# Attention queries packed two heads per column, with scores on their own half of TensorE's rows

## The chip, the cores and the metric

The kernel runs on all 8 cores of one Trainium2 chip. Each core takes one of two batches and a quarter of the output rows of the last layer. The metric is the device time of the slowest core, in microseconds.

## The reference

The input x is 2 x 1024 x 128. The layers are attention A, a routed layer, attention B, and the routed layer again, each on the normalised x and added to x; of the routed layer the kernel computes its closing layer norm. The edit touches attention A, which has 16 heads of width 8:

```python
q = heads(x @ Wq + bq); k = heads(x @ Wk + bk); v = heads(x @ Wv + bv)
scores = jnp.einsum('bhid,bhjd->bhij', q, k) / jnp.sqrt(jnp.float32(dk))
bias = rel_emb[:, rel_idx]                    # by i - j, 511 values per head
attn = jax.nn.softmax(scores + bias[None], axis=-1)
out = jnp.einsum('bhij,bhjd->bhid', attn, v)
```

The second attention (attention B) is causal, has 16 heads of width 8 and an output projection. It works on a core's own rows.

## The kernel before, in words

**Three parts per value.** q and k are cut into three bf16 parts each (cast, remain). Six products of parts make up one f32 product, so a head of width 8 fills 48 rows (ROWS, slots Q_SLOTS and K_SLOTS) of a contraction. Three further rows hold ones on k's side and the three parts of minus the row maximum on q's side (FULL_ROWS = 51), so the exponent comes out of the matmul with its maximum already taken off. A head has a half of 64 rows (TILE). k2 holds two heads in a column of 128 rows, one per half. q2 holds one head per column: its own half has values, the other half is zero, so that a matmul over all 128 rows gives one head's scores.

**Groups.** Heads go in 4 groups of 4, queries in 4 chunks of 256: 16 groups of work, n = 0 to 15, chunk c = n // 4. A group has two passes. The maximum pass has 16 scores of 128 queries by 512 keys (make_score, L628, on PE), whose maximum DVE takes (L1079, and L1086 where the bias has to be added from the tile hankel). POOL splits the maxima into parts, PE turns them (L635), ACT moves them, and they go through DRAM into q2 (turn_maxima, L466 and L471). The step pass has 16 steps (jb, r): for key block jb and row half r, two matmuls of 128 keys by 256 queries, for the heads p = 0 and 1 of that half (step, L648), into one of 3 ring banks. For key blocks near the start or the end of the bias range three matmuls of an identity by hankel_p (L655) add the bias. ACT takes the exponential (L877), and after both steps of a key block PE adds up the weighted values with 9 output columns for each of four heads side by side (weigh, L673, f32).

**Order.** program() writes out one order for all engines. A slot is one step with what is hung on it: one score of group n + 1 or n + 2, at times a piece of attention B, a turn, or the maxima of n + 1. The last 6 scores of n + 1 stand on slots 0 to 5 of group n and the first 10 of n + 2 on slots 6 to 15. Four PSUM banks take turns for scores and all other units. A score of group n waits for k and q of its group (rows_loaded), loaded once for groups 1 to 3 (load_k L435, load_q L442); group 0 is made on the chip (akrows, aqrows). In chunk c = 0 the bias touches 8 of 16 steps, in c = 1 it touches 4, later none.

**Transfers.** SP issues every transfer, in order. In the head: x and weights, the bias table, the ones and zeros that fill rows 48 to 63 of k_rows and q_rows in DRAM (L499, four transfers), the bias of group 0 (load_bias, L450), the stores of the k and q parts (L429), then k, q and bias of group 1, the rest of q, and the maxima of group 0. Behind these come k, q and bias of group 2 and the bias parts (load_bias_parts, L459) of 0 and 1, then those of group 3 after the maxima of group 1.

**Zeroing.** The zero halves of q2 are written by two DVE memsets for the columns of group 0 (L1221) and by two ACT copies for the others (zero_rest, L827).

Of the kernel before, what the change touches and what calls it, by code (L numbers as in the profile page):

```python
# [25 lines left out]
BF16 = mybir.dt.bfloat16  # L26
# [63 lines left out]
def score_units(n):  # L90
    if n < 2:

        return [("score", n, ib, h, kh) for kh in range(2) for h in range(GH) for ib in range(CB)]
    return [("score", n, ib, h, kh) for ib in range(CB) for h in range(GH) for kh in range(2)]
# [88 lines left out]
PROGRAM = program()  # L183
# [41 lines left out]
def layers(nc, x_in, wq, bq, wk, bk, wv, bv, rel, in_projT, out_projT, ln_g, ln_b, own_in, mask_in, out):  # L225
    with ExitStack() as ctx:
# [38 lines left out]
        q2 = sb("q2", [P, H, T], BF16)  # L265
# [56 lines left out]
        first_zeroed = sem("first_zeroed")  # L322
        rest_zeroed = sem("rest_zeroed")
# [77 lines left out]
        def _(sp):  # L401
# [61 lines left out]
            def turn_maxima(n):  # L463
# [6 lines left out]
                for r in range(2):  # L470
                    sp.dma_start(q2[64 * r + ROWS:64 * r + FULL_ROWS, GH * g + r:GH * (g + 1):2, W * c:W * (c + 1)],  # L471
# [35 lines left out]
            sp.wait_ge(ones_stored, 64)  # L507
# [31 lines left out]
        def _(pe):  # L539
# [73 lines left out]
            def make_score(unit):  # L613
# [4 lines left out]
                if n == 0 and ib == 0:  # L618
                    wait_taken(pe, ("akrows", h // 2, kh))
                    wait_taken(pe, ("aqrows",))  # L620
                    pe.wait_ge(first_zeroed, 2)
                elif 0 < n < GROUPS and unit == score_units(n)[0]:
                    pe.wait_ge(rows_loaded[g], 64)
                    pe.wait_ge(rest_zeroed, 2)
# [12 lines left out]
            def step(n, jb, r):  # L637
# [8 lines left out]
                for p in range(2):  # L646
                    dst = ring[s % RING][:, W * p:W * (p + 1)]
                    last = nc.tensor.matmul(dst, k2[:, 2 * g + p, P * jb:P * (jb + 1)],  # L648
                                            q2[:, GH * g + 2 * p + r, W * c:W * (c + 1)], start=True, stop=True)
                    if far:  # L650
                        if jb == NB - FAR + CB * c and r == 0 and p == 0:
                            pe.wait_ge(hankel_p_loaded[n % 2], 16 * loads_of(n))
                        first, blocks = far
                        for part in range(3):
                            last = nc.tensor.matmul(dst[:, 0:P * blocks], ident_b[:, :],  # L655
                                                    hankel_p[n % 2][:, 2 * p + r, part, P * first:P * (first + blocks)],
                                                    start=False, stop=True, skip_group_check=True)
                last.then_inc(score_made, 1)

# [139 lines left out]
            for item in PROGRAM:  # L799
                if item[0] == "step":  # L800
                    step(*item[1:])
# [4 lines left out]
                elif item[0] in make:  # L806
# [3 lines left out]
        def _(act):  # L810
# [11 lines left out]

            def zero_rest(r):

                other = slice(TILE * (1 - r), TILE * (2 - r))
# [625 lines left out]
```

## Time and profile before

| | us |
|---|---|
| median of 3 runs (394.33 to 402.57) | 395.18 |
| profiled execution: span of the slowest core | 394.3 |
| spans of the other cores | 384.1 to 390.7 |
| PE busy, 3316 matmuls | 334.0 |
| DVE busy | 259.7 |
| ACT busy | 227.0 |
| POOL busy | 78.6 |
| step matmuls L648 (512) | 109.5 |
| score matmuls L628 | 84.6 |
| weighted sums L673 (1024) | 81.6 |
| bias matmuls L655 (288) | 39.8 |

The span runs from the first to the last instruction of the slowest core, and the profiled execution's own time is that span with next to nothing around it: the lowest run is 394.33 us. Busy times are shares of that span; the engines work beside each other, so they do not add up. The head lasts until 49.75 us, when the first step starts; the steps last until 344 us, and the last chunk of attention B fills the rest. TensorE's clock is granted in full (2.4 GHz) for most of the span and in half (1.2 GHz) for parts of the first 67 us.

### The profile page before, as it was taken

What the parts mean: (1) busy time and instruction counts of PE and PEld (TensorE: products, weight loads), DVE (VectorE), ACT (ScalarE), POOL (GpSimd) and SP (SyncE); (2) the same over time, 40 slices, a digit from 0 to 9 for tenths busy, and PEclk for the clock granted to TensorE, in tenths of its full rate; (3) what the DMA queues carried; (4) which work ended last, traced back from release to release, by engine and by line L of the source; (5) the groups of instructions that cost most, each with busy time, mean ns of one, the idle gap of its engine ahead of it and who ended that gap; (6) DMA issues with size and microseconds to landing.
All of it is one profiled execution on the core that took longest, in us unless ns stands there. A gap on an engine that the chain in (4) does not pass through costs nothing.

```text
span 394.3 us, 8625 instructions; the slowest of 8 cores (384.1 to 394.3 us)
## 1 busy us (share of the span) xinstructions
PE 334.0 (85%) x3316; PEld 178.5 (45%) x3367; DVE 259.7 (66%) x646; ACT 227.0 (58%) x430; POOL 78.6 (20%) x175
## 2 busy tenths in 40 slices
PE   5872666989999998999997897999899599896882
PEld 2420423545555455555542443545454255444661
DVE  8784651656776897786679776787987323260873
ACT  8571041455564655677664675778567589604660
POOL 6531016040621123010114121011232100130001
PEclk9995686999999999999998998999999899999998
DMA  5686699495875956260000011000002100000000
GB/s 110 159 212 139 187 195 221 113 211 140 262 199 158 259 107 206 67 178 0 3 2 7 0 43 40 3 4 2 3 2 64 23 4 2 2 3 2 2 2 6
DMA packets 31321, 32.93 MB, mean 84 GB/s; under 512 B 2624, under 2 KB 25296, under 8 KB 31280
## 3 DMA queue, kind: packets, MB, share of 16 engines
q1 hardware_dynamic: 31280, 32.37, 32.6%
q8 instruction: 27, 0.44, 0.5%
q14 instruction: 14, 0.11, 0.1%
HBM read 27.15 MB, written 5.21 MB: 82 GB/s over the span
## 4 chain that ended last, share of the span: by engine, by line
PE 51%; DMA 14%; DVE 13%; SPq 8%; issue 6%; ACT 6%; POOL 1%; POOLq 0%; ACTq 0%; DVEq 0%
PE work L648 11%; PE work L673 10%; PE work L628 6%; DVE row_max L1079 5%; PE work L655 5%; PE work L752 4%; DMA m_rows<-mx_rows 4%; DMA k2b<-kb_rows 4%; PE work L789 4%; SPq L429 3%; SPq L478 3%; DMA hankel<-rel_f_rows 2%; PE work L764 2%; DMA k_rows<-parts 2%; PE work L742 2%
## 5 line engine op out<-in xcount | busy, mean ns | idle before, releaser
L877 ACT ACTIVATE probs<-work 128x512 f32<-128x512 f32 x256 | 146.1, 599 | 85.2 <-PE work L648 48.2
L1079 DVE TENSOR_REDUCE row_max<-work 128x1 f32<-128x512 f32 (+1 forms) x240 | 145.8, 633 | 60.8 <-PE work L628 47.1
L648 PE MATMUL work<-q,k 128*128 128x256 bf16 x512 | 109.5, 282 | 4.3 <-DMA q<-m_rows 2.7
L628 PE MATMUL work<-k,q 128*128 128x512 bf16 x215 | 84.6, 400 | 18.7 <-DMA q<-q_rows 7.2
L673 PE MATMUL work<-probs,v_aug 128*9 128x256 f32 x1024 | 81.6, 388 | 1.4 <-ACT probs L877 0.4
L648 PEld LDWEIGHTS work<-q,k 128*128 128x128 bf16 x512 | 42.0, 99 | 70.7 <-ACT probs L877 36.6
L1167 DVE TENSOR_REDUCE minus_bmax<-work 128x1 f32<-128x256 f32 (+3 forms) x32 | 26.0, 819 | 23.9 <-PE work L743 23.9
L655 PE MATMUL work<-hankel_p,ident_b 128*128 128x256 bf16 (+1 forms) x288 | 39.8, 257 | 0.0
L628 PEld LDWEIGHTS work<-k,q 128*128 128x128 bf16 x256 | 25.5, 100 | 31.6 <-issue 15.8
L1296 POOL TENSOR_TENSOR x<-x,att 128x64 f32<-128x64 f32 x16 | 5.1, 322 | 166.8 <-DVE att L1109 166.8
L1265 POOL TENSOR_TENSOR rstd<-var_eps,minus_half 128x2 f32<-128x2 f32 (+2 forms) x22 | 15.1, 688 | 93.8 <-DVE var_eps L1013 93.8
L1086 DVE CUSTOM_DVE_ANT_1 work<-work,hankel 128x512 f32<-128x512 f32 (+2 forms) x48 | 26.6, 561 | 9.5 <-DMA hankel<-rel_f_rows 8.7
L673 PEld LDWEIGHTS work<-probs,v_aug 128*9 128x9 f32 x1024 | 16.1, 88 | 33.9 <-issue 23.2
L655 PEld LDWEIGHTS work<-hankel_p,ident_b 128*128 128x128 bf16 x288 | 27.2, 99 | 4.8 <-issue 0.3
L947 ACT ACTIVATE xT<-work,minus_bmax 128x256 f32<-128x256 f32 (+3 forms) x16 | 12.7, 794 | 19.3 <-DVE minus_bmax L1167 17.9
L789 PE MATMUL work<-k2b 128*128 128x512 bf16 x68 | 17.8, 419 | 4.3 <-POOL k2b L1336 4.1
L742 PE MATMUL work<-k2b,q2b 128*128 128x512 bf16 (+1 forms) x41 | 13.1, 358 | 8.1 <-DMA k2b<-kb_rows 4.9
L947 ACT ACTIVATE xT_keys<-work,minus_bmax 128x256 f32<-128x256 f32 (+3 forms) x16 | 12.7, 794 | 4.5 <-DVE minus_bmax L1167 4.2
L752 PE MATMUL work<-ident,xT 128*128 128x128 f32 x80 | 11.7, 277 | 3.1 <-ACT xT_keys L947 1.8
L789 PEld LDWEIGHTS work<-k2b 128*128 128x128 bf16 x71 | 7.4, 106 | 13.9 <-POOL k2b L1336 4.1
L752 PE MATMUL work<-ident,xT_keys 128*128 128x128 f32 x80 | 11.5, 274 | 0.9 <-ACT xT L947 0.5
L752 PEld LDWEIGHTS work<-ident,xT 128*128 128x128 f32 x80 | 9.1, 141 | 5.5 <-ACT xT_keys L947 2.3
(146 smaller groups left out, 344.9 us busy)
## 6 DMA issues: line engine op xcount, KB each, us to landing
hankel_p<-rel_p_rows SPq DMA_DIRECT2D x8, 1536.0 KB, 10.7
hankel<-rel_f_rows SPq DMA_DIRECT2D x8, 1024.0 KB, 9.1
k<-k_rows SPq DMA_DIRECT2D x6, 256.0 KB, 4.6
q<-q_rows SPq DMA_DIRECT2D x8, 192.0 KB, 4.0
k_rows<-parts SPq DMA_DIRECT2D x6, 192.0 KB
q_rows<-parts SPq DMA_DIRECT2D x6, 192.0 KB, 7.5
kb_rows<-kq_parts SPq DMA_DIRECT2D x18, 64.0 KB, 2.1
k2b<-kb_rows SPq DMA_DIRECT2D x6, 192.0 KB, 3.8
```

Of the source, the lines that this page charges most:

```text
L628: end(nc.tensor.matmul(ps[:, :], q2[:, GH * g + h, q0:q0 + P], k2[:, 2 * g + h // 2, HALF * kh:HALF * (kh + 1)], start=True, stop=True))
L648: last = nc.tensor.matmul(dst, k2[:, 2 * g + p, P * jb:P * (jb + 1)], q2[:, GH * g + 2 * p + r, W * c:W * (c + 1)], start=True, stop=True)
L655: last = nc.tensor.matmul(dst[:, 0:P * blocks], ident_b[:, :], hankel_p[n % 2][:, 2 * p + r, part, P * first:P * (first + blocks)], start= ...
L673: last = nc.tensor.matmul(acc[32 * h:32 * h + VW, 0:W], v_aug[:, jb, GH * g + h, :], probs[at % BUFS][:, r, W * p:W * (p + 1)], start=(jb ...
L742: nc.tensor.matmul(ps[:, k0:k1], q2b[c % 2][:, p, :], k2b[:, p, k0:k1], start=True, stop=True)
L752: last = nc.tensor.transpose(ps[:, P * jb:P * (jb + 1)], probs_b[p % 2][:, P * jb:P * (jb + 1)], ident[:, :])
L789: nc.tensor.matmul(ring[i % RING][:, :], zeros[:, 0:P], zeros[:, 0:HALF], start=True, stop=True)
L877: nc.scalar.activation(probs[at % BUFS][:, r, :], ring[s % RING][:, :], ACT.Exp).then_inc(exp_made, 1)
L947: nc.scalar.activation(probs_b[p % 2][:, 0:keys], ps_of(unit)[:, 0:keys], ACT.Exp, bias=minus_bmax[:, c % 2, p:p + 1]).then_inc(unit_moved, 1)
L1079: last = nc.vector.tensor_reduce(maxima[:, kh:kh + 1], ps[:, 0:near], AX.X, ALU.max)
L1086: last = nc.vector.tensor_tensor_reduce(out=far, in0=far, in1=bias, scale=1.0, scalar=LOWEST, op0=ALU.add, op1=ALU.max, accum_out=maxima[: ...
L1167: nc.vector.tensor_reduce(minus_bmax[:, c % 2, p:p + 1], ps_of(unit)[:, 0:W * (c + 1)], AX.X, ALU.max, negate=True).then_inc(bmax_made, 1)
```

## The change

Columns of q2 now hold two heads, one per row half, as those of k2 do: the tile shrinks from 16 to 8 columns of 1024. Scores and steps take only the rows of their half, 48 and 51 of them. What made the other half zero goes: the two memsets, zero_rest, and their semaphores. Of the fill in DRAM only three rows of ones remain. Loads of k take 51 rows per half and loads of q 48. The order of a group's scores from n = 2 on changes, so that a score's half is not that of the step ahead of it. A step issues its two matmuls first and then three bias matmuls over both heads at once, where it issued matmul and three bias matmuls for each head. The score of a slot is issued from inside step (between), behind all matmuls of the step, which is where it stood.

```diff
-    return [("score", n, ib, h, kh) for ib in range(CB) for h in range(GH) for kh in range(2)]
+    return [("score", n, ib, 2 * p + 1 - r, kh) for ib in range(CB) for p in range(2) for kh in range(2) for r in range(2)]
...
+def first_far(n):
+
+    return next(unit for unit in score_units(n) if unit[4] == 1)
...
-        q2 = sb("q2", [P, H, T], BF16)
+        q2 = sb("q2", [P, PAIRS, T], BF16)
...
-                    sp.dma_start(k2[TILE * r:TILE * (r + 1), 2 * g:2 * g + 2, :], src[r]).then_inc(rows_loaded[g], 16)
+                    sp.dma_start(k2[TILE * r:TILE * r + FULL_ROWS, 2 * g:2 * g + 2, :], src[r][0:FULL_ROWS])\
+                      .then_inc(rows_loaded[g], 16)
...
-                    sp.dma_start(q2[TILE * r:TILE * (r + 1), GH * g + r:GH * (g + 1):2, t], src[r][:, :, t])\
+                    sp.dma_start(q2[TILE * r:TILE * r + ROWS, 2 * g:2 * g + 2, t], src[r][0:ROWS, :, t])\
                       .then_inc(done, 16)
...
-            for i, (rows, const) in enumerate(((k_rows, ones), (q_rows, zeros))):
-                sp.wait_ge(ones_made, i + 1)
-                for half in range(2):
-                    sp.dma_start(rows[2 * half:2 * half + 2, :, ROWS:TILE].rearrange("g h i t -> (g h) i t"), const)\
-                      .then_inc(ones_stored, 16)
+            sp.wait_ge(ones_made, 1)
+            sp.dma_start(k_rows[:, :, ROWS:FULL_ROWS].rearrange("g h i t -> (g h) i t"), ones[0:H * (FULL_ROWS - ROWS)])\
+              .then_inc(ones_stored, 16)
...
-                end(nc.tensor.matmul(ps[:, :], q2[:, GH * g + h, q0:q0 + P],
-                                     k2[:, 2 * g + h // 2, HALF * kh:HALF * (kh + 1)], start=True, stop=True))
+                rows = slice(TILE * (h % 2), TILE * (h % 2) + ROWS)
+                end(nc.tensor.matmul(ps[:, :], q2[rows, 2 * g + h // 2, q0:q0 + P],
+                                     k2[rows, 2 * g + h // 2, HALF * kh:HALF * (kh + 1)], start=True, stop=True))
...
+                rows = slice(TILE * r, TILE * r + FULL_ROWS)
+                dst = ring[s % RING].rearrange("k (p q) -> k p q", p=2)
+                for p in range(2):
+                    last = nc.tensor.matmul(dst[:, p], k2[rows, 2 * g + p, P * jb:P * (jb + 1)],
+                                            q2[rows, 2 * g + p, W * c:W * (c + 1)], start=(p == 0), stop=True,
+                                            skip_group_check=True)
                 far = far_blocks(c, jb)
...
+                if far:
+                    if jb == NB - FAR + CB * c and r == 0:
+                        pe.wait_ge(hankel_p_loaded[n % 2], 16 * loads_of(n))
+                    first, blocks = far
+                    for part in range(3):
+                        last = nc.tensor.matmul(dst[:, :, 0:P * blocks], ident_b[:, :],
+                                                hankel_p[n % 2][:, r:GH:2, part, P * first:P * (first + blocks)],
+                                                start=False, stop=True, skip_group_check=True)
                 last.then_inc(score_made, 1)
+                if between:
+                    make_score(between)
...
-            def zero_rest(r):
-
-                other = slice(TILE * (1 - r), TILE * (2 - r))
-                act.wait_ge(ones_made, 2)
-                nc.scalar.activation(q2[other, GH + r::2, :], zeros[other, :].unsqueeze(1).broadcast_to([TILE, 6, T]),
-                                     ACT.Copy).then_inc(rest_zeroed, 1)
...
-            for r in range(2):
-                other = slice(TILE * (1 - r), TILE * (2 - r))
-                nc.vector.memset(q2[other, r:GH:2, :], 0.0).then_inc(first_zeroed, 1)
```

ACT's move of group 0's q (aqrows) becomes one copy of 128 rows where it was two of 64, and POOL's later constants no longer wait for the zeroing.

## Rows read from the trace of the kernel before

**Rows 1.** The trace in stretches: busy us of each engine, clock, DMA share

```profile
core 0: us, PE busy (x) PEld busy (x) DVE busy (x) ACT busy (x) POOL busy (x), PEclk, DMA share, GB/s
0.00:50.00 50.00, 30.22 (x113) 14.59 (x116) 33.89 (x86) 23.16 (x32) 16.40 (x29) 0.83 0.66 159
50.00:80.00 30.00, 22.30 (x171) 11.32 (x172) 14.18 (x40) 11.48 (x22) 8.07 (x9) 0.83 0.78 178
80.00:132.00 52.00, 50.60 (x476) 28.21 (x483) 34.92 (x99) 28.18 (x53) 14.44 (x33) 1.00 0.76 194
```

**Rows 2.** The same for groups n = 4, 8 and 12

```profile
132.00:147.00 15.00, 14.53 (x141) 7.24 (x141) 14.45 (x55) 9.46 (x19) 4.27 (x10) 1.00 0.67 183
201.00:218.00 17.00, 14.94 (x124) 5.83 (x125) 15.91 (x52) 9.76 (x20) 5.46 (x12) 0.90 0.02 6
270.00:288.00 18.00, 16.44 (x196) 8.17 (x198) 16.38 (x46) 12.23 (x27) 4.28 (x10) 1.00 0.01 2
```

**Rows 3.** Timeline of PE (start, length, operation), plain slots of n = 2

```profile
99.45 0.38 PE L683 MATMUL work<-ident,outT 128*128 128x128 f32 x2
99.67 0.38 PE L648 MATMUL work<-q,k 128*128 128x256 bf16 x2
99.89 0.38 PE L628 MATMUL work<-k,q 128*128 128x512 bf16 x1
100.20 0.62 PE L673 MATMUL work<-probs,v_aug 128*9 128x256 f32 x8
100.75 0.39 PE L648 MATMUL work<-q,k 128*128 128x256 bf16 x2
```

**Rows 4.** Timeline of PE around a matmul of 64 rows

```profile
199.60 0.38 PE L628 MATMUL work<-k,q 128*128 128x512 bf16 x1
199.91 0.27 PE L779 MATMUL work<-ident,att_b 64*128 64x64 f32 x1
200.11 0.39 PE L648 MATMUL work<-q,k 128*128 128x256 bf16 x2
```

**Rows 5.** Groups by line: busy us, mean ns; the weighted sums and the zeroing

```profile
L673 PE MATMUL work<-probs,v_aug 128*9 128x256 f32 x1024 | 81.6, 388 | 1.4 <-ACT probs L877 0.4
...
L827 ACT ACTIVATE q<-k2b 64x6144 bf16<-64x6144 bf16 x2 | 10.6, 5314 | 0.0
```

**Rows 6.** Stretches as in rows 1, four short ones

```profile
14.40:16.40 2.00, 0.27 (x3) 0.09 (x1) 2.00 (x3) 2.00 (x5) 1.30 (x2) 1.00 0.53 184
18.40:20.40 2.00, 2.00 (x12) 1.03 (x11) 0.11 (x2) 1.15 (x2) 0.00 (x0) 1.00 0.96 205
59.00:63.00 4.00, 0.22 (x1) 0.14 (x2) 0.00 (x0) 0.00 (x0) 4.00 (x2) 0.62 0.99 232
78.00:82.00 4.00, 3.95 (x38) 1.79 (x40) 3.61 (x10) 3.36 (x7) 0.00 (x0) 1.00 0.88 208
```

**Rows 7.** Timeline of the SP queue, DMA issues of the head

```profile
11.34 1.39 SPq L499 DMA_DIRECT2D k_rows<-k2b  x2
12.78 2.04 SPq L499 DMA_DIRECT2D q_rows<-k2b  x2
...
16.49 6.92 SPq L429 DMA_DIRECT2D k_rows<-parts  x6
...
31.44 1.32 SPq L435 DMA_DIRECT2D k<-k_rows  x2
```

**Rows 8.** Timeline of PE in group n = 0

```profile
62.78 0.59 PE L628 MATMUL work<-k,q 128*128 128x512 bf16 x1 [6.85 <-issue]
63.16 0.63 PE L648 MATMUL work<-q,k 128*128 128x256 bf16 x2
63.59 0.63 PE L628 MATMUL work<-k,q 128*128 128x512 bf16 x1
```

**Rows 9.** Chain of waits that ended last, 50 to 90 us

```profile
77.83 9.56 DMA hankel<-rel_f_rows
```

**Rows 10.** Timeline of DVE, first of the two q2 memsets

```profile
1.93 0.91 DVE L1221 MEMSET q<- 64x1024 uint32 x1 [0.27 <-issue]
```

More of the change, by code:

```diff
@@ L180, in attend_b @@
     return out
-PROGRAM = program()
+PROGRAM = tuple(program())
 ON_SCALAR = ("maxima", "xT", "q", "aqrows", "yT", "kqv", "qrows", "bscore", "bweigh", "battT")
@@ L321, in layers @@
         flip_made = sem("flip_made")
-        first_zeroed = sem("first_zeroed")
-        rest_zeroed = sem("rest_zeroed")
         ones_made = sem("ones_made")
@@ L470, in turn_maxima @@
                 for r in range(2):
-                    sp.dma_start(q2[64 * r + ROWS:64 * r + FULL_ROWS, GH * g + r:GH * (g + 1):2, W * c:W * (c + 1)],
+                    sp.dma_start(q2[64 * r + ROWS:64 * r + FULL_ROWS, 2 * g:2 * g + 2, W * c:W * (c + 1)],
                                  m_rows[n, :, r].rearrange("a p b t -> a p (b t)")).then_inc(mx_loaded, 16)
@@ L506, in _ @@
             sp.dma_start(rel_p_rows, rel_p[:, :, :]).then_inc(rel_p_stored, 16)
-            sp.wait_ge(ones_stored, 64)
+            sp.wait_ge(ones_stored, 16)
             load_k(1)
@@ L620, in make_score @@
                     wait_taken(pe, ("aqrows",))
-                    pe.wait_ge(first_zeroed, 2)
                 elif 0 < n < GROUPS and unit == score_units(n)[0]:
                     pe.wait_ge(rows_loaded[g], 64)
-                    pe.wait_ge(rest_zeroed, 2)
                 elif c == 1 and unit == score_units(n)[0]:
@@ L635, in make_maxima, with step @@
                 end(nc.tensor.matmul(ps[0:24, 0:P], mx_parts[:, n % 2], ident_b[:, :], start=True, stop=True))
-            def step(n, jb, r):
+            def step(n, jb, r, between):
                 c, g = n // GROUPS, n % GROUPS
@@ L644, in step @@
                     pe.wait_ge(exp_made, s - RING + 1)
-                far = far_blocks(c, jb)
[L646 to L657, printed above, removed]
+                rows = slice(TILE * r, TILE * r + FULL_ROWS)
[4 more added lines that the diff above has]
+                                            skip_group_check=True)
+                far = far_blocks(c, jb)
+                if far:
[6 more added lines that the diff above has]
+                                                start=False, stop=True, skip_group_check=True)
                 last.then_inc(score_made, 1)
+                if between:
+                    make_score(between)
             def weigh(n, jb):
@@ L798, in _ @@
                     "bturn": make_bturn, "battT": make_battT, "project": make_project}
-            for item in PROGRAM:
+            for before, item, after in zip((None,) + PROGRAM, PROGRAM, PROGRAM[1:] + (("end",),)):
                 if item[0] == "step":
-                    step(*item[1:])
+                    step(*item[1:], after if after[0] == "score" else None)
                 elif item[0] == "weigh":
@@ L805, in _ @@
                     warm(item[1])
-                elif item[0] in make:
+                elif item[0] in make and not (item[0] == "score" and before[0] == "step"):
                     make[item[0]](item)
@@ L865, in move_aqrows @@
                 wait_made(act, unit)
-                for r in range(2):
-                    rows = slice(TILE * r, TILE * (r + 1))
-                    last = nc.scalar.activation(q2[rows, r:GH:2, 0:W],
-                                                ps_of(unit)[rows, :].rearrange("p (q t) -> p q t", q=2), ACT.Copy)
-                last.then_inc(unit_moved, 1)
+                nc.scalar.activation(q2[:, 0:2, 0:W], ps_of(unit).rearrange("p (q t) -> p q t", q=2), ACT.Copy)\
+                  .then_inc(unit_moved, 1)
             def step(n, jb, r):
@@ L969, in _ @@
             place_slots()
-            zero_rest(0)
             move = {"maxima": move_maxima, "akrows": move_akrows, "aqrows": move_aqrows, "xT": move_xT, "q": move_q, "yT": move_yT, "kqv": move_kqv, "krows": move_krows,
@@ L977, in _ @@
                     cast(*item[1:])
-                    if item[1:] == ("q1", 1):
-                        zero_rest(1)
                 elif item[0] == "split":
@@ L1080, in use_score @@
                 if near < HALF:
-                    if block == CB * c and h == 0:
+                    if unit == first_far(n):
                         dve.wait_ge(hankel_loaded[n % 2], 16 * loads_of(n))
@@ L1218, in _ @@
                 nc.vector.memset(m[:, :, :, :], 0.0).then_inc(places_made, 1)
-            for r in range(2):
-                other = slice(TILE * (1 - r), TILE * (2 - r))
-                nc.vector.memset(q2[other, r:GH:2, :], 0.0).then_inc(first_zeroed, 1)
             nc.vector.memset(acc[:, :], 0.0).then_inc(dve_consts, 1)
@@ L1375, in later_constants @@
                 elif n == 3:
-                    pool.wait_ge(ones_stored, 64)
-                    pool.wait_ge(rest_zeroed, 2)
+                    pool.wait_ge(ones_stored, 16)
                     wait_made(pool, score_units(1)[0])
```

## Prediction, written before the changed kernel ran

> **What bounds the kernel now.** I read the stretches first. From 0 to 50 us TensorE (PE) is busy 30.2 us and from 50 to 80 us 22.3 of 30, at a mean clock share of 0.83, while the DMA engines are busy 0.66 and 0.78 of the time: head and group n = 0 hang on transfers. From 80 to 132 us PE is busy 50.6 of 52 us at full clock, so there each column that PE streams costs time [rows 1]. The same holds up to 345 us but for the groups n = 4, 8 and 12, where DVE is busy 14.5 of 15, 15.9 of 17 and 16.4 of 18 us [rows 2]: PE time saved or lost there changes nothing. The last 49 us hold no step and no score, and the edit does not touch them.
>
> The timeline of PE prices a slot. Two step matmuls of 256 columns take 0.22 us (99.67 to 99.89). The score has the same 512 columns, but the weighted sum behind it starts after 0.31 us (99.89 to 100.20): 0.09 us are lost on entering the sum's form, 9 output columns in place of 128. The sum takes 0.55 us to the next step; its two rounds of 256 f32 columns would take 0.43 (two turns of 128 f32 columns take 0.22, 99.45 to 99.67), so leaving costs another 0.12 [rows 3]. The one matmul of 64 rows pays the same: 0.31 us from the score before it to its start, so 0.09 lost, and 0.20 to the next step for 64 columns worth 0.06 [rows 4]. I take 0.10 us for each change of form.
>
> **PE's part.** Steps and scores go from 128 rows to a half of 64; identity, bias, turns, attention B and sums keep theirs. Walking both program orders, PE changes form 302 times before and 513 after: 211 more. Per group: n = 0: 15; n = 1 to 3: 17 each; n = 4 to 7: 10, 15, 20, 24; n = 8 to 13: 5, 7, 9, 8, 8, 8; n = 14, 15: 12 and 17; ahead of the steps 2. On the other side a score stands right behind a step without bias and on the other row half 168 times: 4; 8 each; 11 each; 15 each; 6 and 0. If it starts with the step's second matmul, that one's 256 columns, 0.11 us [rows 3], drop out. The first matmul cannot be covered, since the second waits for it on its own half and the score stands behind both; the next step is on the score's half. That matmuls on different parts of the array run together is seen on output columns: 1024 of 388 ns fill only 81.6 us, 4.9 at a time [rows 5]. For row halves no row shows it, so the bound is 0 to 0.11 us each.
>
> Where PE binds: n = 1 to 3, 51 x 0.10 - 24 x 0.11 = +2.5 us; n = 5 to 7, 59 x 0.10 - 33 x 0.11 = +2.3; n = 9, 10, 11, 13, 32 x 0.10 - 60 x 0.11 = -3.4; n = 14, 1.2 - 0.7 = +0.5; n = 15 would be +1.7, of which I take half, since without scores the exps press too. The groups 4, 8, 12 hide theirs behind DVE, group 0 behind its stall. Sum **+3 us**. With changes of form free it is -13, with no overlap +16. The bias matmuls become half as many and twice as wide: same columns, 0. DVE's new order of heads has the same tiles: 0.
>
> The Trainium skill, "TensorEngine Tiling (Array Packing)", section "Key Properties", says that a change of tiling mode drains TensorE and a change of tile does not; the trace agrees for 9 columns and for 64 rows. "TensorE: Matmul & The Clock Gate", Part 3, says matmuls on distinct row groups start some 4 ns apart; by that the overlap is whole, and no run here shows it.
>
> **The transfers.** The fill of spare rows (L499) shrinks from four transfers of 256 KB to one of 96 KB. While these four were queued the DMA share stood at 0.53; with the 128-partition bias load behind them it was 0.96 [rows 6]. Their leading size is 8: they ran on 8 of 16 engines, 184 / (0.53 x 16) = 21.7 GB/s each. So the leading size sets the number of engines. The k loads of groups 1 to 3 now lead with 51 = 3 x 17 partitions in place of 64. I take 3 engines: 2 x 51 x 4 KB = 418 KB over 3 are 139 KB per engine, where 524 KB over 16 were 33 KB. The extra 106 KB take 4.9 us at 21.7 GB/s; at the rate of 59 to 63 us, 232 / (0.99 x 16) = 14.6 [rows 6], 7.3 us. The q loads lead with 48 and lose a quarter of their bytes.
>
> The Trainium skill, "DMA: Bandwidth & Descriptors", section "Why a DMA increments its semaphore by 16 and not by 1", says that the engine count is the largest number up to 16 that divides the slowest dimension on both sides: 3 for 51, 16 for 48 and 64. The share of 0.53 agrees.
>
> *Head.* For it: SP issues one fill instead of four, which took 3.4 us, and the k stores behind them start at 16.49 [rows 7]; eight engines lose 131 KB, 6.0 us. Against it: group 1's k load, 4.9 to 7.3 us longer, with group 1's bias, the q stores and the maxima's round trip behind it on the same engines. Net 0, between -5 and +4. The zeroing goes: two 5.3 us copies on ACT [rows 5] and two 0.91 us memsets on DVE [rows 10]. The first copy ends before ACT's first move of xT and the second before the maxima, so ACT's are free; DVE's lie ahead of the norm, whose x lands then too: inside the head's range.
>
> *Group 0.* PE sat idle 6.85 us until 62.78 [rows 8]: the first score of n = 2 waits for k and q of group 2, queued behind 1.5 MB of bias parts. Three engines get 106 KB more in front of it: between the two rates, **+6 us**. The bias for those scores is queued behind and moves along.
>
> *Group 1.* k of group 3 lands just before its first score now, and the bias load behind it, 77.83 to 87.4, is on the chain that ended last [rows 9]. It moves by 4.9 to 7.2 us (208 / (0.88 x 16) = 14.8 GB/s per engine [rows 6]); I take **+5**, as PE has four score banks to work ahead. From group 4 on k stays; only q loads follow.
>
> *Clock.* After the stall a step and a score take 0.43 us each (63.16 to 63.59) where they take 0.22 warm [rows 3, 8]; the stretch from 59 to 63 us has a share of 0.62 [rows 6], between 1.2 and 2.4 GHz. A stall of 5 us at 83 us, where the clock now is full, may bring such a stretch too. It costs half of its length: 0 if none comes, 4 if it lasts 8 us; for some 4 us I take **+2**.
>
> **Sum.** 394.3 + 3 + 0 + 6 + 5 + 2 = **410 us**. The span of the profiled execution is 394.3, the median of the runs 395.2; I carry the span.
>
> **Rivals.**
> A, forecast, 410 us: **0.47**.
> B, the half rows do not overlap: the score starts only when the second step matmul has streamed, as 128-row matmuls do now. +16 in place of +3: 424 us, **0.12**. The columns of rows 5 speak against it.
> C, 51 partitions spread over all engines: the terms +6, +5, +2 vanish, the smaller fill gives 0 to 3 us: 396 us, **0.18**. For it: no transfer of the trace with an odd leading size is large enough to be read.
> D, going from half rows to full rows is free, the one way that ends not slower: place, the 211 new changes; price, -13 in place of +3, so 394 us with the slow k loads; it decides once a change costs under 0.02 us. Against it stands the 0.09 us of rows 4: **0.10**. With C as well, 380 us: **0.08**, the only case faster by over 2%.
> The edit does nothing that is seen (neither overlap nor drain, k loads as before), 394 us: **0.05**.
>
> Faster by over 2% (the least that a measurement tells from no change, under 387.3 us): 0.08. Within: C, D and the last, 0.33. Slower (over 403.1): 0.59. The range reaches from near D to B: 390 to 424 us.
>
> **What would show it.** From issue to landing each k load takes 5 us or more longer, the group's first included; PE stays idle until 67 to 70 us in group 0 and has a new stall between 83 and 90 us. Form: 0.31 us from a biased step's last matmul of 512 columns to the score. Overlap: a score's start within 20 ns of the second step matmul, 0.33 us per plain slot. Group n = 2 gets longer by 0.8 us, n = 9 shorter by 0.9. It is wrong if k lands as fast as before, or if the groups 1 to 3 get shorter.

## The result, and the profile after

The changed kernel takes 421.5 us in the median of 4 runs (416.4 to 422.2), the kernel before 394.75 beside it; the ratio is 1.0645, with a 95% interval of 1.0558 to 1.0732. That is slower, inside the range and 11.5 us above the forecast of 410. Some runs of every kernel (of the kernel before those near 402 us) are slowed on one die by something that is not in the kernel; the ratios, and the medians of the experiments below, leave them out.

The spans and granted clocks of the cores of the changed kernel come first.

```profile
core 0: 401.5 us, clock 0.889
...
core 5: 419.6 us, clock 0.852
...
die 0 (median of its cores): 410.6 us, clock 0.870
die 1 (median of its cores): 413.1 us, clock 0.862
```

No core is spared. In the kernel before the clocks are about 0.95, here between 0.852 and 0.889. Below I use the **core mean**: the mean span of the eight cores in one profiled execution, 388.8 us before and 411.1 after. It is steadier than the slowest core; in the four runs of the changed kernel it lies between 408.0 and 411.1. The same stretches as in [rows 1], first core 0, then core 5, which set the end:

```profile
core 0: us, PE busy (x) PEld busy (x) DVE busy (x) ACT busy (x) POOL busy (x), PEclk, DMA share, GB/s
0.00:50.00 50.00, 34.15 (x138) 15.24 (x139) 34.65 (x93) 14.54 (x34) 16.41 (x29) 0.79 0.63 174
50.00:80.00 30.00, 23.96 (x97) 5.33 (x95) 9.02 (x24) 6.33 (x12) 8.07 (x9) 0.50 0.63 146
80.00:132.00 52.00, 51.33 (x415) 17.01 (x414) 34.49 (x100) 28.29 (x54) 14.44 (x33) 1.00 0.55 167
```

```profile
core 5: us, PE busy (x) PEld busy (x) DVE busy (x) ACT busy (x) POOL busy (x), PEclk, DMA share, GB/s
50.00:80.00 30.00, 19.41 (x99) 4.83 (x95) 9.46 (x24) 6.62 (x12) 8.07 (x9) 0.61 0.62 145
80.00:132.00 52.00, 50.46 (x319) 13.96 (x319) 26.75 (x75) 22.39 (x42) 13.03 (x27) 0.74 0.56 146
```

From 50 to 80 us PE did 97 matmuls where it did 171 [rows 1], at half clock (1.2 GHz) throughout. On core 5 the half clock goes on into group 1: 319 matmuls from 80 to 132 us, at a busy share of 0.97. "PE busy" alone would have read as a full engine; the count of instructions and the clock beside it show that it is not.

The slots of one group n are told apart in the traces by ACT's move of `outT`, once per group. Means over eight cores, in us, with the time at half clock in brackets:

| | first step | n = 0 | 1 | 2 | 5 | 9 | 10 | 14 | end | at half clock |
|---|---|---|---|---|---|---|---|---|---|---|
| before | 48.3 | 28.0 (10.6) | 17.8 (0) | 17.3 (0) | 18.9 (0) | 17.0 (0) | 18.3 (0.9) | 23.0 (1.7) | 388.8 | 36.0 |
| after | 46.3 | 39.7 (36.6) | 19.2 (3.4) | 17.7 (0.3) | 20.0 (3.4) | 19.3 (9.0) | 20.5 (7.3) | 28.1 (15.4) | 411.1 | 108.7 |

Of the 22.3 us, 11.7 lie in group 0 and 5.1 in group 14; in group 14 no k load is under way. The kernel before has some half clock behind 67 us too: 4.3 us in groups 8, 10 and 14 and 5.3 behind the steps.

**The slots.** PE's timeline of the changed kernel, core 0: plain slots of group 2 (start, length, operation), then two slots with bias.

```profile
102.08 0.62 PE L678 MATMUL work<-probs,v_aug 128*9 128x256 f32 x8
102.63 0.28 PE L649 MATMUL work<-q,k 51*128 51x256 bf16 x1
102.64 0.39 PE L629 MATMUL work<-k,q 48*128 48x512 bf16 x1
102.75 0.27 PE L649 MATMUL work<-q,k 51*128 51x256 bf16 x1
102.86 0.38 PE L629 MATMUL work<-k,q 48*128 48x512 bf16 x1
102.87 0.38 PE L649 MATMUL work<-q,k 51*128 51x256 bf16 x2
103.18 0.60 PE L678 MATMUL work<-probs,v_aug 128*9 128x256 f32 x5
...
105.93 0.62 PE L678 MATMUL work<-probs,v_aug 128*9 128x256 f32 x8
106.48 0.39 PE L649 MATMUL work<-q,k 51*128 51x256 bf16 x2
106.80 0.82 PE L658 MATMUL work<-hankel_p,ident_b 128*128 128x512 bf16 x3
107.56 0.39 PE L629 MATMUL work<-k,q 48*128 48x512 bf16 x1
107.78 0.38 PE L649 MATMUL work<-q,k 51*128 51x256 bf16 x2
108.09 0.82 PE L658 MATMUL work<-hankel_p,ident_b 128*128 128x512 bf16 x3
108.85 0.39 PE L629 MATMUL work<-k,q 48*128 48x512 bf16 x1
109.17 0.40 PE L678 MATMUL work<-probs,v_aug 128*9 128x256 f32 x4
```

In the plain pair a score (L629) starts 0.01 us after the *first* matmul of its step (102.63 and 102.64) and ahead of the second (102.75), although it stands behind both in the program. Two steps, two scores and the sum take 1.10 us (102.08 to 103.18); without overlap they would take 0.87 for their columns and 0.65 for the sum with its two changes of form as in [rows 3], 1.52. So 0.21 us drop out per slot, not 0.11. With bias, the two slots and the sum take 3.24 us (105.93 to 109.17). From the last bias matmul's start (the third in 106.80 to 107.56) to the score it is 0.31 us, as for the form changes of [rows 4].

**The transfers.** The SP queue of the changed kernel, core 0, and the stall of group 0 on PE:

```profile
10.92 0.68 SPq L501 DMA_DIRECT2D k_rows<-k2b  x1
...
15.09 4.95 SPq L432 DMA_DIRECT2D k_rows<-parts  x6
...
25.43 0.72 SPq L438 DMA_DIRECT2D k<-k_rows  x2
...
42.79 1.84 SPq L438 DMA_DIRECT2D k<-k_rows  x2
```

```profile
57.68 0.62 PE L629 MATMUL work<-k,q 48*128 48x512 bf16 x2 [6.04 <-DMA q<-q_rows]
58.06 0.63 PE L649 MATMUL work<-q,k 51*128 51x256 bf16 x2
```

With the small fill the first k load is issued at 25.43 instead of 31.44 [rows 7]. On core 0 the stall ends 5 us *earlier* than before [rows 8] and is no longer, but core 0 is the mildest case. Core 1, before and after:

```profile
58.46 0.58 PE L628 MATMUL work<-k,q 128*128 128x512 bf16 x1 [4.40 <-issue]
```

```profile
64.60 0.61 PE L629 MATMUL work<-k,q 48*128 48x512 bf16 x2 [10.47 <-DMA q<-q_rows]
```

In the mean of the eight cores the stall grows from 5.6 us (3.6 to 6.9) to 9.0 (6.0 to 11.0), and it ends at 61.5 us instead of 60.2. The page names the q load as the releaser; one wait covers the k and the q load. On core 0 the semaphore of this wait has 40 records: 2 soon after the k issues, 26 from 49.0 to 50.05 us, and 12 from 52.43 to 57.55, just before PE goes on at 57.68. They do not tell whether the last one is of the k load or of a part of q queued behind it. From the first k issue to the last landing of k and q, the loads of groups 1, 2 and 3 take 11.0, 17.6 and 10.5 us in the mean of the cores; before they took 6.1, 13.2 and 6.1.

### The profile page after: what moved, and what is told of

Its sections match the earlier page's. It is cut to its first block, busy times and chain, and to the rows that moved or that the text cites. A ratio compares the mean times of both kernels' runs of the same rounds, so it can differ in the third digit from the quotient of the medians.

```text
span 419.6 us, 8372 instructions; the slowest of 8 cores (401.5 to 419.6 us)
## 1 busy us (share of the span) xinstructions
PE 356.3 (85%) x3223; PEld 142.3 (34%) x3223; DVE 256.0 (61%) x644; ACT 215.9 (51%) x427; POOL 78.7 (19%) x175
## 4 chain that ended last, share of the span: by engine, by line
PE 56%; DVE 14%; DMA 14%; SPq 6%; ACT 5%; issue 4%; POOL 1%; POOLq 0%; ACTq 0%; DVEq 0%
PE work L678 12%; PE work L649 9%; DMA q<-q_rows 8%; PE work L658 7%; PE work L629 7%; DVE row_max L1071 7%; PE work L757 5%; PE work L794 3%; PE work L747 2%; PE work L769 2%; SPq L432 2%; DMA m_rows<-mx_rows 2%; DMA k2b<-kb_rows 2%; SPq L482 2%; ACT probs L872 2%
## 5 line engine op out<-in xcount | busy, mean ns | idle before, releaser
L629 PE MATMUL work<-k,q 48*128 48x512 bf16 x256 | 99.8, 433 | 22.1 <-DMA q<-q_rows 17.9
L649 PE MATMUL work<-q,k 51*128 51x256 bf16 x512 | 100.0, 299 | 0.1
L678 PE MATMUL work<-probs,v_aug 128*9 128x256 f32 x1024 | 91.2, 428 | 3.9 <-ACT outT L879 2.2
L649 PEld LDWEIGHTS work<-q,k 51*128 51x128 bf16 x512 | 31.2, 98 | 80.7 <-ACT probs L872 40.1
L629 PEld LDWEIGHTS work<-k,q 48*128 48x128 bf16 x256 | 23.9, 96 | 54.8 <-issue 33.2
L658 PE MATMUL work<-hankel_p,ident_b 128*128 128x512 bf16 (+1 forms) x144 | 40.7, 399 | 0.0
L678 PEld LDWEIGHTS work<-probs,v_aug 128*9 128x9 f32 x1024 | 16.6, 90 | 34.8 <-issue 21.1
L747 PE MATMUL work<-k2b,q2b 128*128 128x512 bf16 (+1 forms) x48 | 15.5, 381 | 8.0 <-DMA k2b<-kb_rows 6.0
L658 PEld LDWEIGHTS work<-hankel_p,ident_b 128*128 128x128 bf16 x144 | 11.0, 104 | 17.9 <-issue 14.7
L757 PE MATMUL work<-ident,xT 128*128 128x128 f32 x80 | 13.9, 312 | 2.2 <-ACT xT_keys L942 1.2
L757 PE MATMUL work<-ident,xT_keys 128*128 128x128 f32 x80 | 13.0, 297 | 0.9 <-ACT xT L942 0.5
```

What stands on the lines that cost most here:

```text
L629: end(nc.tensor.matmul(ps[:, :], q2[rows, 2 * g + h // 2, q0:q0 + P], k2[rows, 2 * g + h // 2, HALF * kh:HALF * (kh + 1)], start=True, sto ...
L649: last = nc.tensor.matmul(dst[:, p], k2[rows, 2 * g + p, P * jb:P * (jb + 1)], q2[rows, 2 * g + p, W * c:W * (c + 1)], start=(p == 0), sto ...
L658: last = nc.tensor.matmul(dst[:, :, 0:P * blocks], ident_b[:, :], hankel_p[n % 2][:, r:GH:2, part, P * first:P * (first + blocks)], start= ...
L678: last = nc.tensor.matmul(acc[32 * h:32 * h + VW, 0:W], v_aug[:, jb, GH * g + h, :], probs[at % BUFS][:, r, W * p:W * (p + 1)], start=(jb ...
L747: nc.tensor.matmul(ps[:, k0:k1], q2b[c % 2][:, p, :], k2b[:, p, k0:k1], start=True, stop=True)
L757: last = nc.tensor.transpose(ps[:, P * jb:P * (jb + 1)], probs_b[p % 2][:, P * jb:P * (jb + 1)], ident[:, :])
```

## The experiments

**First set: the k loads and the order in a slot.** Theory at that point: the k loads of 51 rows make the loss. Rival: PE's part, with the score behind the bias, makes it.

`e1_k48` is the changed kernel with k loads of 48 rows; the rows of ones are loaded once.

```diff
-  sp.dma_start(k2[TILE*r:TILE*r + FULL_ROWS, 2*g:2*g + 2, :], src[r][0:FULL_ROWS])
+  sp.dma_start(k2[TILE*r:TILE*r + ROWS, 2*g:2*g + 2, :], src[r][0:ROWS])
+  # once, ahead of load_k(1): rows ROWS:FULL_ROWS of pairs 2 to 7
```

> The changed kernel with one thing undone: the k loads of groups 1 to 3 take 48 rows per half (16 engines) instead of 51 (3 engines); the three rows of ones go into k2 once, in two small transfers ahead of them. Theory T (the 3-engine k loads and the half-clock stretches that hang on their stalls make the loss): 396 to 404 us, the first score of n = 2 at 60 to 63 us instead of 58 to 65, group n = 0 about 5 us shorter, full clock from about 67 us on. Rival P (PE's own part, changes of form and a clock that falls because PE is less busy, makes the loss): 415 us or more, with the long half-clock stretch in group 0 still there.

`e2_before51` is the kernel before with each k load cut in two, 51 and 13 rows.

```diff
-  sp.dma_start(k2[TILE*r:TILE*(r + 1), 2*g:2*g + 2, :], src[r])
+  for s0, s1 in ((0, FULL_ROWS), (FULL_ROWS, TILE)):
+      sp.dma_start(k2[TILE*r + s0:TILE*r + s1, 2*g:2*g + 2, :], src[r][s0:s1])
```

> The kernel before with one thing added: each half of a k load is split into 51 rows (3 engines) and 13 rows (13 engines); matmuls, fill and zeroing stay as before. Theory T: 404 to 415 us, with the first scores of n = 2 and n = 3 some 5 to 7 us later and a longer half-clock stretch. Rival P: 394 to 398 us, since the loads are hidden or only shift.

`e3_first` is the changed kernel with the score issued between the step's two matmuls and the bias; `e4_k48_first` is that with the loads of `e1_k48`.

```diff
       last = nc.tensor.matmul(dst[:, p], k2[rows, ...], q2[rows, ...], ...)
+  if between:
+      make_score(between)
   far = far_blocks(c, jb)
   ...
   last.then_inc(score_made, 1)
-  if between:
-      make_score(between)
```

> The changed kernel with the slot's score issued ahead of the three bias matmuls instead of behind them; the count of form changes stays. 44 biased steps are followed by a score. Theory T with whole overlap (0.21 us per slot, as the trace after shows in plain slots): 44 x 0.21 = 9 us less, so 409 to 415 us, groups n = 1 to 3 at 16.0 us instead of 17.6. Rival (overlap only with the second matmul, 0.11 us each): 5 us less, 16.8 us per group. Rival (the exps wait for the score's bank): no gain.

> Both edits together: 48-row k loads and the score ahead of the bias. Theory T: the sum of both gains, 386 to 395 us, faster than the kernel before by 0 to 2%. Rival P: 405 us or more.

Medians: `e1_k48` 415.7 us, `e2_before51` 414.7, `e3_first` 411.6, `e4_k48_first` 400.7; the kernel before took 394.8 and 397.5 beside them. Two runs of it are few, so I read the profiled executions, one for each kernel:

| | first step | n = 0 | 1 | 2 | 14 | core mean | at half clock |
|---|---|---|---|---|---|---|---|
| e1_k48 | 43.9 | 36.0 | 17.6 | 17.6 | 28.7 | 403.4 | 94.8 |
| e2_before51 | 50.7 | 32.7 | 19.8 | 17.3 | 22.5 | 401.4 | 45.2 |
| e3_first | 46.6 | 31.8 | 21.1 | 16.6 | 27.4 | 403.2 | 101.9 |
| e4_k48_first | 42.9 | 26.9 | 16.9 | 16.3 | 28.2 | 388.8 | 85.9 |

Both theories hold half. `e1_k48` came out where the rival had it (415 or more), `e2_before51` where the theory of the loads had it. `e3_first` is in its range of 409 to 415, though its group 1 took 21.1 us where 16.0 was expected. `e4_k48_first` missed: 386 to 395 were expected, 405 or more by the rival. The thin loads cost the old kernel 12.6 us (388.8 to 401.4) and the new one 7.7 (411.1 to 403.4). But `e1_k48`, without them, is still 14.6 us above the kernel before, with 94.8 us at half clock, and group 14 at 28.7 us. The order in a slot matters: on top of the 48-row loads it gives 14.6 us (403.4 to 388.8), 9.1 of them in group 0. With both edits the core mean is 388.8 us, the same as before the change, although 50 us more pass at half clock; in groups 1 to 3 this kernel is the faster one. The slow `e2_before51` has no more than 45 us at half clock: slow loads alone do not bring it.

**Second set: what brings the half clock.** In `e5_same` each score stands on its own step's row half (`2 * p + r` in place of `2 * p + 1 - r` in the list of score units); nothing else differs from the changed kernel.

> Edit: the changed kernel with the maximum-pass matmuls behind a step on the step's own row half (in both orders each matmul keeps 64 rows or less). Overlap theory (different row halves run beside each other, 0.21 us saved in a slot): the saving goes, a plain slot of group 2 takes again 1.4 to 1.5 us against 1.10 us on PE from weigh to weigh, groups 1 to 3 take 1.5 to 3 us more each (17.6 -> 19 to 21 us), in all +5 to +15 us, unless the other engines set these groups. If the half clock comes from PE being less occupied for the overlap, time at half clock falls from 109 us per core towards 60; if it comes from half-row matmuls as such, it stays at 100 or more. Rival: rows do not matter to the start of a matmul, all stays within 2 us of the changed kernel.

It took 426.6 us, a single run, with 111 us at half clock by its clocks, against 416.4 to 422.2 us and 101 to 109 in the four runs of the changed kernel. The time lies in the expected range, but the mechanism missed: two plain slots and the sum were to take 1.4 to 1.5 us again. PE's timeline, core 2:

```profile
98.32 0.62 PE L678 MATMUL work<-probs,v_aug 128*9 128x256 f32 x8
98.87 0.40 PE L649 MATMUL work<-q,k 51*128 51x256 bf16 x4
99.10 0.39 PE L629 MATMUL work<-k,q 48*128 48x512 bf16 x2
99.42 0.62 PE L678 MATMUL work<-probs,v_aug 128*9 128x256 f32 x8
```

Two slots and the sum still take 1.10 us. The four step matmuls, two on each half, are through in the time of two (98.87 to 99.10), and the two scores share theirs likewise (99.10 to 99.42). So this edit did not take the overlap away, it only moved it, and it cannot tell what the overlap does to the clock. Whether this order is worse than that of the changed kernel, one run does not show.

`e6_full` is the changed kernel with all 128 rows in scores and steps, each result being the sum over two heads; the spare rows are zeroed once by POOL. Order and transfers stay.

```diff
-  rows = slice(TILE * r, TILE * r + FULL_ROWS)      # the step; the score alike
+  rows = slice(0, P)
```

> Edit: the changed kernel with all 128 rows in the maximum-pass matmuls and the step's matmuls (the rows between are zeroed once by POOL); each result is then the sum over two heads, so only the time is to be read. Same transfers, same order, same slow k loads. Half-row theory (half-row matmuls bring the half clock): time at half clock falls from 109 us per core to 45 to 60 (e2_before51 with the same loads had 45), group 14 from 28 to 23 us, group 0 from 39.7 to 31 to 33 us, kernel 8 to 15 us faster than the changed kernel although the overlap is lost. Load theory (the slow k loads bring it): stays at 90 or more at half clock, group 0 at 38 to 40 us, kernel as slow as the changed one or a few us slower for the lost overlap.

```profile
core 0: 387.4 us, clock 0.961
...
core 5: 389.0 us, clock 0.958
...
die 0 (median of its cores): 390.7 us, clock 0.959
die 1 (median of its cores): 389.7 us, clock 0.956
```

It took 400.5 us, 1.0076 of the kernel before (1.0011 to 1.014). Its core mean is 390.4, its time at half clock 33.9 us, less than the 45 to 60 that I expected, group 0 takes 31.2 and group 14 21.4. Its PE waits as long for the same loads: the stall of group 0 is 9.9 us in the mean of the cores (9.0 in the changed kernel), and the page of its slowest core, core 1, has

```profile
L631 PE MATMUL work<-k,q 128*128 128x512 bf16 x256 | 99.2, 392 | 22.6 <-DMA q<-q_rows 18.7 <-DVE row_max L1073 1.8 <-DVE v_aug L1058 0.9
```

On the changed kernel's page (core 5) the same line waits 17.9 us for that load. With the same wait, the same order and the same transfers, the rows of the matmuls are worth 20.7 us (411.1 to 390.4) and 75 us at half clock. This is clear of the scatter: over all runs the time at half clock by their clocks is 34 to 38 us here and 101 to 109 in the changed kernel. What is lost there is lost by the row halves and not by longer waits.

`e8_busy` is `e4_k48_first` with one more 128-row matmul of 512 columns ahead of each step of groups 0 and 14; its result is overwritten.

```diff
+  if n == 0:  matmul(ring[s % RING], zeros[:, 0:P], zeros[:, 0:HALF])
+  elif n == 14:  matmul(ring[s % RING], ident_b, hankel_p[1][:, 0, 0, 0:HALF])
   rows = slice(TILE * r, TILE * r + FULL_ROWS)
```

> Edit: e4_k48_first with one more 128-row, 512-column matmul (its result overwritten) ahead of each step of groups 0 and 14, 32 in all, 0.21 us each at full clock. Clock theory (half-row work too thin for the clock): half clock in group 0 falls from 15.5 to under 8 us and in group 14 from 15.4 to under 5 us; group 14 takes 23 to 25 us in place of 28.2, group 0 24 to 26 in place of 26.9; 3 to 6 us faster than e4. Rival (groups 0 and 14 wait for something else and the clock merely shows it): group 14 stays at 28 us or grows by up to 3.4 us with its extra work, e8 the same as e4 or up to 6 us slower.

The two kernels in group 14 on core 0, first `e4_k48_first`, then `e8_busy`:

```profile
288.00:313.00 25.00, 20.75 (x198) 8.53 (x195) 8.83 (x13) 16.59 (x30) 1.41 (x6) 0.86 0.10 21
```

```profile
290.00:314.00 24.00, 21.64 (x212) 9.27 (x209) 8.45 (x13) 16.60 (x28) 1.41 (x6) 1.00 0.09 19
```

Group 14 has no half clock any more (15.4 to 0 us, mean of the cores) and takes 25.1 us in place of 28.2, *with* 3.4 us of extra work. So this group was slow because of the clock. Group 0 did not follow: 15.1 us at half clock as before, and 28.9 us in place of 26.9. The median of `e8_busy` is 394.7 us, 6.0 under `e4_k48_first` and 0.9932 of the kernel before (0.9871 to 0.9993). The expectation for group 0 missed.

**Third set: one kind on half rows, and what the small fill is worth alone.** `e7_small_fill` is the kernel before (128 rows, one head per column) with the small fill, loads of 48 rows, the ones loaded once and the spare rows zeroed by POOL.

```diff
-  for i, (rows, const) in enumerate(((k_rows, ones), (q_rows, zeros))):  # four fills
+  sp.dma_start(k_rows[:, :, ROWS:FULL_ROWS]..., ones[0:H * (FULL_ROWS - ROWS)])
-  k2[TILE*r:TILE*(r + 1), ...], src[r]            # q loads alike
+  k2[TILE*r:TILE*r + ROWS, ...], src[r][0:ROWS]
+  # POOL, ahead of load_k(1): memset of k2's pairs 2 to 7 and of q2's own-half rows 32 to 63
```

> Edit: the kernel before (128-row matmuls, heads apart) with the changed kernel's small fill, k and q loads of 48 rows, the ones loaded once and the pads zeroed by POOL at 16 us. Theory (head gain comes from the smaller fill and does not need the packing): first step 3 to 5 us earlier than before (48.3 -> 43.5 to 45.5 us mean), half clock stays near 36 us, all other groups as before, 3 to 6 us faster than before. Rival (POOL's zeroing, 6 to 8 us, delays the q1 remainder and the k load, or the next wait takes the gain): within 1 us of before or slower.

> The same kernel as e7_small_fill, to have it beside these three and with a narrower interval: 0.975 to 0.99 of the kernel before, first step at 43 to 45 us in the mean, 20 to 30 us at half clock.

It is faster than both kernels: 387.6 us, 0.9812 of the kernel before (0.9629 to 0.9995), and the second time 389.4 us, 0.9825 (0.9771 to 0.988). The first step comes at 43.9 us (48.3 before) and group 0 takes 26.1 (28.0); the other groups stay within 0.5 us. Time at half clock is 24.7 and 29.2 us where I expected some 36 the first time. The SP queue of `e7_small_fill`, core 0:

```profile
15.99 4.95 SPq L430 DMA_DIRECT2D k_rows<-parts  x6
...
26.33 0.58 SPq L510 DMA_DIRECT2D k<-k_rows  x2
26.96 0.78 SPq L436 DMA_DIRECT2D k<-k_rows  x2
```

The k load goes out at 26.96 where it went at 31.44 [rows 7].

`e9_score_half` and `e10_step_half` are `e7_small_fill` with only the scores (48 rows) or only the step's matmuls (51 rows) on their row half; the other kind and all else stay on 128 rows.

```diff
+  rows = slice(TILE * (h % 2), TILE * (h % 2) + ROWS)   # e9, in the score
+  rows = slice(TILE * r, TILE * r + FULL_ROWS)          # e10, in the step
```

> Edit: e7_small_fill with the maximum-pass matmuls on their own row half (48 rows), the step's matmuls and all else on 128 rows, so no pair of matmuls stands on two halves. Form-change theory (each change between 128 rows and a half costs about 0.09 us and half rows bring the half clock when they are a small part of the work): two changes a slot, 0.18 us, PE-bound groups 1 to 3 grow from 17.4 to 18.5 to 20 us, half clock grows from 25 us to 35 to 60, kernel 4 to 12 us slower than e7. Rival (the half clock comes from the step's half-row matmuls or the overlap alone): half clock stays under 30 us and the kernel within 5 us of e7.

> Edit: e7_small_fill with the step's matmuls on their own row half (51 rows), the maximum-pass and bias matmuls on 128 rows. In the old order the step's two matmuls stand apart by the bias where there is one. If both kinds of half-row matmul weigh by their time, the half clock lies where e9 has it or above (a slot has two step matmuls of 256 columns, one maximum-pass matmul of 512), 35 to 70 us, group 14 (no or few maximum-pass matmuls in it) rises from 22.5 towards 26 to 28 us, and the kernel is 5 to 15 us slower than e7. Rival: the steps' half rows do not matter to the clock, group 14 stays at 22 to 23 us and half clock under 30 us.

| | n = 0 | 1 | 2 | 9 | 14 | core mean | at half clock | ratio to before |
|---|---|---|---|---|---|---|---|---|
| e7_small_fill | 26.1 | 17.5 | 17.4 | 17.0 | 22.5 | 381.2 | 24.7 | 0.981 |
| e9_score_half | 29.5 | 19.7 | 19.7 | 19.1 | 21.2 | 409.8 | 38.2 | 1.051 (1.045 to 1.057) |
| e10_step_half | 32.2 | 21.4 | 21.4 | 18.9 | 23.1 | 419.5 | 39.5 | 1.076 (1.069 to 1.083) |

PE's timelines in group 2 tell the price, `e7_small_fill` first, then `e9_score_half`, both on core 2:

```profile
103.14 0.39 PE L653 MATMUL work<-q,k 128*128 128x256 bf16 x2
103.37 0.38 PE L633 MATMUL work<-k,q 128*128 128x512 bf16 x1
103.59 0.38 PE L653 MATMUL work<-q,k 128*128 128x256 bf16 x2
```

```profile
111.60 0.39 PE L654 MATMUL work<-q,k 128*128 128x256 bf16 x2
111.92 0.39 PE L634 MATMUL work<-k,q 48*128 48x512 bf16 x1
112.24 0.44 PE L689 MATMUL work<-ident,outT 128*128 128x128 f32 x2
```

From the step to the score it is 0.32 us in place of 0.23: 0.09 us for one change of form. From the score to the full-row operation behind it it is 0.32 in place of 0.22: 0.10 us. Here no matmul runs beside another, and 28.6 us (381.2 to 409.8) are lost though groups 1 to 15 have no half clock at all: its 38.2 us lie ahead of the first step, in group 0 and behind group 15. The clock came as expected. The time did not, I had 4 to 12 us: priced were the groups 1 to 3, and the changes bind in nearly all. Counted in the records of core 1, `e9_score_half` changes form 371 times more than `e7_small_fill` and `e10_step_half` 461 times more, and the losses of 28.6 and 38.3 us come to 0.08 us for each change in both. `e10_step_half` missed likewise, 38 us against 5 to 15, and its group 14 stayed at 23.1 where I had 26 to 28.

`e11_small_first` is `e7_small_fill` with the score between the step's two matmuls and the bias, the bias for both heads in one matmul.

> Edit: e7_small_fill with a slot's maximum-pass matmul straight behind the step's two matmuls and ahead of the bias, which is added for both heads at once (3 matmuls of twice the columns in place of 6). VectorE gets its work earlier by 0.4 to 0.8 us in slots with bias; on the changed kernel this gave about 1.2 us in each of groups 1 to 3. If that came from VectorE's start, the same here: 2 to 4 us faster than e7. If it came from the form changes that it saved (half rows next to half rows), nothing here: within 1.5 us of e7, or 1 to 2 us slower since ScalarE gets its scores later.

It took 390.3 us, 0.9838 (0.9786 to 0.989), the same as `e7_small_fill`; in group 3 seven of its eight cores take 17.2 us against 17.3. So what the order gave in the packed kernel did not come from VectorE's earlier start. The trace records of `e1_k48` and `e4_k48_first` show what did change there: in each of groups 1 to 3 PE changes form three times less (34 to 31), and on core 0 14 or 15 of 16 scores start beside a step matmul where 8 did. At the prices above that is more than enough for the 0.7 to 1.3 us by which these groups became shorter.

## Why the prediction came out as it did

Three pairs of kernels take the change apart, core mean to core mean. Before to `e2_before51`, the thin k loads: 388.8 to 401.4, **+12.6**. `e2_before51` to `e6_full`, the small fill, no zeroing on ACT and DVE, the new order and layout, on full rows: 401.4 to 390.4, **-11.0**. `e6_full` to the changed kernel, the row halves: 390.4 to 411.1, **+20.7**. The slowest core lies another 3.0 us further from the mean than before. 394.3 + 12.6 - 11.0 + 20.7 + 3.0 = 419.6 us, its span. The order of the pairs is a choice: undone on the new kernel the loads give 7.7. And these are single executions: the means over several executions of each kernel (389.0, 402.0, 391.4 and 409.5) give +13.0, -10.6 and +18.1.

**The transfers (+6 and +5): right in sum, and that in part by luck.** Predicted 11, measured 12.6 on the old kernel: 4.7 in group 0 and 2.0 in group 1, where the two terms stood, and 2.4 ahead of the first step, 1.2 in group 4 and 3.2 in group 6, for which the sum had nothing. Each load of 51 rows raised its semaphore in 4 records, one soon after the issue and three later, where one of 48 rows has 16; so few engines carried it. By the Trainium skill, "DMA: Bandwidth & Descriptors", section "Why a DMA increments its semaphore by 16 and not by 1", a transfer uses the largest number of engines up to 16 that divides its slowest dimension on both sides, which makes 3 for 51 rows and 16 for 48; the trace agrees. From issue to landing the loads took 4.9, 4.4 and 4.4 us longer than before, just under the 5 that I had named. I had PE idle until 67 to 70 us; it went on at 57.7 to 64.6, since maxima and loads began earlier. Of the new stall of 5 us in group 1 nothing is seen but 1.1 us on core 5, and group 1 grew by 1.4 us and not 5.

**The head (0): nearly right, but the gain behind it was left out.** The first step came 2.0 us earlier (48.3 to 46.3), inside the -5 to +4 that I gave. The thin load cost 2.4 us there and the small fill and its company gave 5.0 (50.7 to 45.7). But they gave 11.0 us in all, most of the other 6 in groups 0, 4, 6 and 14, and the sum has no term for these.

**Changes of form (0.10 us each): right,** 0.09 and 0.10. In the records of core 1 they are some 200 more and not 211. That group 4 hides them behind DVE did not hold in `e9_score_half`, where it grew from 14.9 to 17.1 us; [rows 2] have PE as busy as DVE there.

**The overlap (0.11 us per plain slot): the step "the first matmul cannot be covered" failed.** 0.21 us drop out, and 156 of core 0's 256 scores start within 20 ns of a step's matmul (I had counted 168). By my own sum for n = 2 and 3 together, 34 x 0.10 - 16 x 0.11 = +1.6 us becomes 34 x 0.10 - 16 x 0.21 = 0; measured are +0.7. Rival B is refuted. A plain slot's step and score take 0.23 us (102.63 to 102.86) where I had 0.33; group 2 grew by 0.4 and not 0.8. Group 9 became longer by 2.3 where I had it shorter by 0.9, with 9.0 us at half clock. An estimate from these figures fits: 7 changes cost 0.7, 15 overlaps of 0.21 give 3.15, and half of 9.0 us is 4.5, together +2.05. Group 11, with no half clock, became shorter by 1.1.

**The clock (+2): the term that was mis-sized most, and its reason was wrong.** I tied one cold stretch of 4 us to one new stall in group 1. Measured are 72.7 us more at half clock, most of them in groups 0, 5, 9, 10 and 14; together PE's part and the clock, +5 in my sum, are 20.7. At half a microsecond for each at half clock the 75 us between `e6_full` and the changed kernel would be some 37; so some of them fell into waiting or were won back by the overlap, and no run here splits the 20.7. A waiting PE does not explain it, as `e6_full` waits as long and keeps its clock. Nor do the numbers that are multiplied: the kernel before and `e7_small_fill`, with zeros in half of q2's rows, keep theirs as well. Core 5 of the changed kernel, ahead of its second cold stretch and in it:

```profile
73.50:87.10 13.60, 12.28 (x104) 3.99 (x107) 8.41 (x25) 7.17 (x14) 1.09 (x5) 1.00 0.77 184
87.10:114.40 27.30, 27.30 (x121) 6.14 (x113) 9.62 (x22) 8.05 (x15) 3.15 (x14) 0.50 0.54 132
```

PE is recorded busy 12.28 of the 13.6 us before the clock falls, and 27.3 of 27.3 at half clock, in which it does little more than group 1 (29.7 us there, 17.6 on core 0). A high share of busy time in the record did not keep the clock here.

**What stays open.** Half rows bring the half clock when scores *and* steps stand on them and run beside each other; with one kind alone (38 to 40 us, against 24.7 in `e7_small_fill`) they do so mostly in group 0, which has 17 to 18 us of it in place of 6.2. What it is about them stays open, and two readings are left. The overlap leaves PE with less work between its waits; or the half rows bring it by themselves where both kinds stand on them. `e9_score_half` and `e10_step_half` fit both, since there PE has hardly any slack (argued, not shown). `e8_busy` shows that more full-row work helps in group 14, where it also shortens PE's longest idle time (2.5 to 1.3 us, mean of the cores), and fits both too. Why `e8_busy` does not help in group 0 is open as well. A kernel with both kinds on half rows and no overlap would tell; `e5_same` was meant to be it and is not.

The direction and the range held; of the cases, the forecast's mechanism of slow loads and changes of form came, with a larger loss (the clock) and a larger gain (the fill) than it had. That the total came within 11.5 us is partly luck, as these two errors have opposite signs; by the number alone it lies nearer to B, 424 us, whose mechanism did not come. Rival B fell by the overlap seen, C by the landings, D by the 0.09 us.

## What to carry to other kernels

Packing two operands on the row halves saves nothing by itself where PE has the same columns to stream: it pays two changes of form, wins them back only where a partner stands next to it on the other half, and here lost the clock. Split such a change into its parts before it is judged: the smaller fill and loads alone made the kernel before nearly 2% faster (0.9825), and they came with row halves that cost 5% (20.7 of 390.4 us). And read the clock and the instruction count beside PE's busy share in each stretch; a term for the clock belongs to every group, not only to the one with a new stall: in groups 5, 9 and 14 clock was lost although PE's idle time in them grew by 0.4 us at most.

## What was new about the hardware

Matmuls on different row halves do not keep the program's order in their starts: the score behind two matmuls of the other half started 0.01 us after the first, 0.11 us ahead of the second (102.63, 102.64, 102.75). The Trainium skill, "TensorE: Matmul & The Clock Gate", Part 3, has matmuls on distinct row groups start some 4 ns apart; here 154 of the 156 pairs on core 0 start 3 to 7 ns apart. The Trainium skill, "TensorE: Matmul & The Clock Gate", Part 2, section "Step-by-step: what each phase is for", says that matmuls stay in program order; across row halves the trace shows otherwise.

The half clock depended on the rows of the matmuls and not on the wait: 33.9 us with 128 rows and 108.7 with 51 and 48, at the same loads and the same order.
